# The attention output is turned and divided in 32x32 blocks on VectorE in place of TensorE

**Trace summary.** How to read it: one execution, slowest core, us unless ns; L and a number is a source line. 1 busy time by engine, 2 the same in 40 slices (tenths; PEclk the granted TensorE clock), 3 DMA queues, 4 the chain that set the end, 5 groups by cost and what they waited for, 6 DMA issues and landing times.

```text
span 828.5 us, 27918 instructions
## 1 busy us (share of the span) xinstructions
PE 764.4 (92%) x8512; PEld 551.3 (67%) x8512; DVE 570.9 (69%) x1830; ACT 436.0 (53%) x1032; POOL 488.4 (59%) x718
## 2 busy tenths in 40 slices
PE   4699999999999999999999999998249999999995
PEld 3466666666666666666666666665138888888874
DVE  4767787777877777777777777774657666666542
ACT  3266666666666666666666666655104333333331
POOL 4677677776777667777677776775342443333311
PEclk8799999999999999999999999999659999999999
DMA  5777667776677766787767877672351222222210
GB/s 172 192 188 201 178 169 194 196 202 180 168 194 197 199 192 182 208 206 216 201 185 207 211 211 202 171 189 64 152 188 46 87 79 79 77 77 86 86 33 8
DMA packets 101990, 129.90 MB, mean 157 GB/s; under 512 B 11725, under 2 KB 88551, under 8 KB 101416
## 3 DMA queue, kind: packets, MB, share of 16 engines
q1 hardware_dynamic: 96616, 115.96, 52.1%
q0 software_dynamic: 4480, 12.85, 5.0%
q10 hardware_dynamic: 832, 0.27, 0.2%
HBM read 93.92 MB, written 36.04 MB: 157 GB/s over the span
## 4 chain that ended last, share of the span: by engine, by line
PE 89%; DVE 3%; issue 3%; POOL 2%; DMA 1%; ACT 0%; ACTq 0%; POOLq 0%; DVEq 0%
PE ps L1445 12%; PE ps L1465 11%; PE ps L1235 10%; PE ps L1200 10%; PE ps L1194 9%; PE ps L1251 9%; PE ps L1265 8%; PE ps L1174 5%; PE ps L1286 4%; PE ps L1314 4%; PE ps L1300 2%; PE ps L1289 1%; PE ps L1430 1%; PE ps L1185 1%; PE ps L1307 1%
## 5 line engine op out<-in xcount | busy, mean ns | idle before, releaser
L903 ACT ACTIVATE arena_b<-ps 128x448 f32<-128x448 f32 (+1 forms) x384 | 194.0, 540 | 120.2 <-PE ps L1194 87.4
L1642 DVE CUSTOM_DVE_ANT_0 arena_w<-ps,arena_w 112x375 bf16<-112x375 f32 x256 | 140.2, 548 | 77.5 <-PE ps L1174 72.6
L1642 DVE CUSTOM_DVE_ANT_0 arena_b<-ps,arena_w 112x375 bf16<-112x375 f32 x256 | 139.7, 546 | 0.0
L1200 PE MATMUL ps<-arena_b,arena_w 128*128 128x448 bf16 x384 | 131.4, 357 | 0.4 <-DVE arena_b L1653 0.4
L1194 PE MATMUL ps<-arena_b 128*128 128x224 f16 x768 | 131.7, 260 | 0.0
L1061 ACT ACTIVATE arena_b<-ps,b_sb 128x256 f32<-128x256 f32 (+1 forms) x168 | 63.1, 437 | 128.8 <-PE ps L1445 128.8
L1445 PE MATMUL ps<-arena_b,w_parts 128*128 128x256 f16 (+1 forms) x1008 | 107.4, 257 | 2.1 <-DVE arena_b L1878 1.6
L837 POOL DMA_INDIRECT arena_b<-rows,arena_b x35 | 36.3, 1036 | 111.9 <-DVE arena_b L1909 82.9
L1194 PEld LDWEIGHTS ps<-arena_b 128*128 128x128 f16 x768 | 72.5, 98 | 42.4 <-issue 6.1
L678 POOL TENSOR_TENSOR arena_w<-arena_w 128x448 f16<-128x448 f16 x64 | 65.7, 1047 | 59.0 <-ACT arena_w L928 58.9
L1445 PEld LDWEIGHTS ps<-arena_b,w_parts 128*128 x1008 | 88.5, 97 | 17.0 <-issue 4.2
(11 more groups left out here) (212 smaller groups left out, 1257.3 us busy)
## 6 DMA issues: line engine op xcount, KB each, us to landing
arena_b<-k_spill SPq DMA_DIRECT2D x128, 192.0 KB, 3.9
arena_b<-in_L_ffn_W SPq DMA_DIRECT2D x64, 256.0 KB, 4.6
arena_b<-q_spill SPq DMA_DIRECT2D x128, 112.0 KB, 4.3
k_spill<-arena_b SPq DMA_DIRECT2D x32, 384.0 KB, 2.5
arena_b<-in_ctx SPq DMA_DIRECT2D x32, 375.0 KB, 5.0
arena_w<-in_x SPq DMA_DIRECT2D x64, 112.0 KB, 4.7
q_spill<-arena_w SPq DMA_DIRECT2D x32, 224.0 KB, 2.1
rows<-arena_w SPq DMA_DIRECT2D x32, 224.0 KB, 2.3
```

The lines of the kernel that those rows point to most:

```text
L903: nc.scalar.activation(probsT[u % PROB_BUFFERS][0:n], scoreT_bank[c][0:n, 0:QUAD * T], ACT.Exp, scale=1.0 / SCALE_SCORES).then_inc(probs_r ...
L1200: return pe.matmul(scoreT_bank[c][:, 0:QUAD * T], mask_keys[:, quad, c, :], max_rows[par].rearrange("p h t -> p (h t)"), start=start, stop ...
L1642: nc.vector.tensor_tensor_reduce(out=masked_scores[r % 2], in0=shared_bank[r][0:T, 0:S], in1=mask_bias, scale=-1.0, scalar=3.4e38, op0=ALU ...
```

**Timings so far.**

| what | value |
|---|---|
| time, median of 3 runs | 830.5 us (829.02 to 830.7) |
| profiled execution: its own time, and its span | 830.29 us, 828.5 us |
| busy share of the span: TensorE, its weight load | 92%, 67% |
| busy share: VectorE, ScalarE, GpSimd | 69%, 53%, 59% |
| chain of waits that ended last, TensorE's part | 89% |
| the same line of two steps, first start to next (TensorE, 300.57 and 317.57 us) | 17.0 us |
| granted TensorE clock, mean | 0.967 |
| DMA | 129.90 MB, mean 157 GB/s |

**Reference program.**

```python
# attention of one batch; q comes from layernorm(x), k and v from ctx
qh, kh, vh = split_heads(q @ wq_w + wq_b), split_heads(k @ wk_w + wk_b), split_heads(v @ wv_w + wv_b)
attn = softmax(qh @ kh.T / sqrt(16) + mask * -1e9)
out = merge_heads(attn @ vh)              # (T, 256)
x = x + out @ wo_w + wo_b
# experts
xn = rmsnorm(layernorm(x)) * rms_w
scores = softmax(xn @ gate_w.T); e = argmax(scores)
x = x + max(scores) * (silu(xn @ W1[e] + b1[e]) @ W2[e] + b2[e])
```

**Modification.** The P.V result is turned straight out of PSUM inside 32x32 blocks by VectorE, divided there in that layout, and turned in blocks again into the operand of the output projection. TensorE's two sets of turns and ScalarE's two copies are gone. In the block layout the heads come in another order, so the rows of the output weight and of the values' bias are laid out in that order ahead of the launch. VectorE's first turn stands behind the maxima of the first quad and ahead of the keys; the division and the second turn stand behind the maxima of the second quad and the keys.

```diff
@@ -262,9 +262,9 @@
         masked_scores = [carve("ab"[i], T, (S + 1) // 2).bitcast(BF16)[:, 0:S] for i in range(2)]
         maxima = carve("a", T, P)
         max_rows = [carve("a", P, QUAD * T // 2).bitcast(BF16).rearrange("p (h t) -> p h t", h=QUAD) for _ in range(2)]
-        oT = carve("b", P, 4, T)
-        rden = carve("a", T, H)
-        att = carve("b", T, D)
+        heads = carve("b", P, 2, QUADS * T // 64, 32)
+        rden = carve("a", P, 2, QUADS * T // 64)
+        att = carve("b", P, QUADS * T // 64, 2, DH)
         attT = carve("b", P, DT, T)
         st1 = carve("b", T, 6)
         mv1 = carve("b", T, 2)
@@ -421,12 +421,10 @@
         scoresT_ready = sem("scoresT_ready")
         probs_ready = sem("probs_ready")
         pv_done = sem("pv_done")
-        out_copied = sem("out_copied")
-        heads_ready = sem("heads_ready")
+        heads_turned = sem("heads_turned")
         rden_ready = sem("rden_ready")
         att_ready = sem("att_ready")
-        attT_ready = sem("attT_ready")
-        attT_copied = sem("attT_copied")
+        attT_turned = sem("attT_turned")
         wo_ready = sem("wo_ready")
         x1_ready = sem("x1_ready")
         rows_spilled = [sem("rows_spilled0"), sem("rows_spilled1")]
@@ -944,26 +942,12 @@
                                      bank[0:n, (c % 2) * D:(c % 2 + 1) * D].rearrange("p (h d) -> p h d", h=H),
                                      ACT.Copy, scale=1.0 / SCALE_V).then_inc(values_copied, 1)
 
-            def copy_heads(st):
-                b = st.batch(2)
-                act.wait_ge(pv_done, QUADS * (b + 1))
-                wait_count(act, heads_ready, b)
-                nc.scalar.activation(oT, out_bank[:, 0:4 * T].rearrange("p (g t) -> p g t", g=4),
-                                     ACT.Copy).then_inc(out_copied, 1)
-
             def copy_queries_in(b):
                 act.wait_ge(xnT_ready, b + 1)
                 wait_count(act, queries_ready, b)
                 nc.scalar.activation(xnT, proj_bank[1][:, 0:DT * T].rearrange("p (j t) -> p j t", j=DT),
                                      ACT.Copy).then_inc(xnT_copied, 1)
 
-            def copy_attention(st):
-                b = st.batch(2)
-                act.wait_ge(attT_ready, b + 1)
-                wait_count(act, wo_ready, b)
-                nc.scalar.activation(attT, tail_bank[:, 0:DT * T].rearrange("p (j t) -> p j t", j=DT),
-                                     ACT.Copy).then_inc(attT_copied, 1)
-
             def copy_factor(st):
                 b = st.batch(3)
                 wait_apart(act, ln2_rstd, b + 1, act_passed)
@@ -971,8 +955,6 @@
 
             def step(st):
 
-                if st.exists(2):
-                    copy_heads(st)
                 if st.exists(1):
                     exponentials(st, 0, (0, 1))
                 if st.exists(-1):
@@ -986,8 +968,6 @@
                     exponentials(st, 1, (0, 1, 2))
                 if st.exists(-1):
                     keys_high(st.batch(-1), st.parity(-1), 1)
-                if st.exists(2):
-                    copy_attention(st)
                 if st.exists(0):
                     copy_values(st.batch(0), st.parity(0), 1)
 
@@ -1151,15 +1131,11 @@
                     pe.wait_ge(values_copied, CHUNKS * b + 1)
                     if st.exists(-1):
                         pe.wait_ge(k_low_ready, DT * (b + 1) + 1)
-                    if st.exists(2):
-                        pe.wait_ge(att_ready, st.batch(2) + 1)
                 elif quad == 2:
 
                     pe.wait_ge(values_copied, CHUNKS * b + 2)
                     if st.exists(-1):
                         pe.wait_ge(k_low_ready, DT * (b + 2))
-                    if st.exists(2):
-                        pe.wait_ge(attT_copied, st.batch(2) + 1)
                 else:
 
                     if st.exists(-1):
@@ -1227,7 +1203,7 @@
                 if quad == 0:
                     pe.wait_ge(values_copied, CHUNKS * (b + 1))
 
-                    wait_count(pe, out_copied, b)
+                    wait_count(pe, heads_turned, b)
                 for c in range(CHUNKS):
                     n, u = ROWS[c], CHUNKS * quad + c
                     pe.wait_ge(probs_ready, UNITS * b + u + 1)
@@ -1290,26 +1266,11 @@
                                    start=k == 0, stop=k == DT - 1)
                 mm.then_inc(queries_ready, 1)
 
-            def transpose_heads(st):
-                b = st.batch(2)
-                bank_free(st, 0, 2)
-                wait_count(pe, x1_ready, b)
-                wait_count(pe, gate_added, b)
-                pe.wait_ge(out_copied, b + 1)
-                for g in range(4):
-                    mm = pe.transpose(tail_bank[0:T, g * P:(g + 1) * P], oT[:, g, :], ident[:, :])
-                mm.then_inc(heads_ready, 1)
-
-            def transpose_attention(st):
-                bank_free(st, 1, 2)
-                pe.wait_ge(att_ready, st.batch(2) + 1)
-                for j in range(DT):
-                    mm = pe.transpose(tail_bank[:, j * T:(j + 1) * T], att[:, j * P:(j + 1) * P], ident[0:T, 0:T])
-                mm.then_inc(attT_ready, 1)
-
             def project_attention(st):
                 bank_free(st, 2, 2)
-                pe.wait_ge(attT_copied, st.batch(2) + 1)
+                wait_count(pe, x1_ready, st.batch(2))
+                wait_count(pe, gate_added, st.batch(2))
+                pe.wait_ge(attT_turned, st.batch(2) + 1)
                 for j in range(DT):
                     mm = pe.matmul(tail_bank[0:T, 0:WO_COLS], attT[:, j, :], wo_sb[:, j, :],
                                    start=j == 0, stop=j == DT - 1)
@@ -1330,8 +1291,6 @@
                     project_keys(st, 0)
                 if st.exists(1):
                     scores_transposed(st, 0, (2,))
-                if st.exists(2):
-                    transpose_heads(st)
                 if st.exists(0):
                     project_values(st, 0)
                 if st.exists(1):
@@ -1345,8 +1304,6 @@
                     scores_transposed(st, 1, (1, 2))
                 if st.exists(-1):
                     project_keys(st, 1)
-                if st.exists(2):
-                    transpose_attention(st)
                 if st.exists(0):
                     project_values(st, 1)
                 if st.exists(1):
@@ -1660,15 +1617,26 @@
                 nc.vector.tensor_scalar(row_tile[par][:, 0:D], row_tile[par][:, D:], mv2[:, 0:1], ln2, ALU.subtract,
                                         ALU.mult).then_inc(centred_ready, 1)
 
+            def turn_heads(st):
+
+                b = st.batch(2)
+                dve.wait_ge(pv_done, QUADS * (b + 1))
+                nc.vector.transpose(heads.rearrange("p s k w -> p (s k w)"), out_bank[:, 0:QUADS * T]
+                                    ).then_inc(heads_turned, 1)
+
             def divide_heads(st):
+
                 b = st.batch(2)
-                heads = tail_bank[0:T, :].rearrange("p (h w) -> p h w", w=32)
-                dve.wait_ge(heads_ready, b + 1)
-                nc.vector.reciprocal(rden, heads[:, :, DH]).then_inc(rden_ready, 1)
+                dve.wait_ge(heads_turned, b + 1)
+                nc.vector.reciprocal(rden, heads[:, :, :, DH]).then_inc(rden_ready, 1)
                 dve.wait_ge(rden_ready, b + 1)
-                nc.vector.tensor_tensor(att.rearrange("p (h d) -> p h d", h=H), heads[:, :, 0:DH],
-                                        rden.unsqueeze(2).to_broadcast([T, H, DH]), ALU.mult
+                nc.vector.tensor_tensor(att.rearrange("p k s d -> p s k d"), heads[:, :, :, 0:DH],
+                                        rden.unsqueeze(3).to_broadcast([P, 2, QUADS * T // 64, DH]), ALU.mult
                                         ).then_inc(att_ready, 1)
+                dve.wait_ge(att_ready, b + 1)
+                wait_count(dve, wo_ready, b)
+                nc.vector.transpose(attT.rearrange("p j t -> p (j t)"), att.rearrange("p k s d -> p (k s d)")
+                                    ).then_inc(attT_turned, 1)
 
             def add_residual(st):
                 b, par = st.batch(2), st.parity(2)
@@ -1693,12 +1661,12 @@
                 if not st.in_loop and st.base == 0:
                     keys_low(0, 0, 1, scoreT_bank[0])
                     scale_masks()
+                if st.exists(2):
+                    turn_heads(st)
                 if st.exists(-2):
                     queries_stats(st.batch(-2), st.parity(-2), st.half(-2))
                 if st.exists(-1):
                     keys_low(st.batch(-1), st.parity(-1), 0)
-                if st.exists(2):
-                    divide_heads(st)
 
                 if st.exists(0):
                     row_maxima(st, 1)
@@ -1709,6 +1677,8 @@
                     centre(st)
                 if st.exists(-1):
                     keys_low(st.batch(-1), st.parity(-1), 1)
+                if st.exists(2):
+                    divide_heads(st)
 
                 if st.exists(0):
```

(7 more changed lines are left out.)

**Predicted.** The prediction took TensorE in the attention loop as the bound: 0.65 us a batch gained, 0.15 us given back, so 0.5 us times 32 = 16 us. Likeliest was 814 us, range 808 to 824 us.

**Outcome.** Change in run time: -1.6%.

| what | before | after |
|---|---|---|
| time, median | 830.6 us | 816.8 us (816.35 to 818.31) |
| span of the profiled execution | 828.5 us | 816.6 us |
| one batch in the loop, mean of 23 | 17.23 us | 16.64 us |

The ratio is 0.9836 (95% interval 0.9816 to 0.9856): the change makes the kernel 1.6% faster, 13.8 us of the 20.8 us that TensorE's turns had taken.

A forecast was written before the change was run, and what follows sets the result against it.

The forecast's parts named there:

- TensorE's time: Attention loop: six matrix turns leave TensorE, 0.43 + 0.22 = 0.65 us a batch, 20.8 us over 32 batches.
- Nothing for ScalarE's copies: Two ScalarE copies (0.54 and 0.35 us) go too; ScalarE is about half busy, so no gain counted.
- VectorE's new work fits in its idle time: About 0.85 us more a batch on VectorE; most fits in 1.02 and 1.20 us idle ahead of its row maxima.
- The batch of 17.0 us: Attention loop before the change: a batch takes 17.0 us, with TensorE's matmuls filling nine tenths or more of nearly every slice.
- The give-back of 0.15 us a batch: Loop: taken off the gain for the first turn pushing back the keys' low part, and jitter in the second stretch.
- The way to the other side that was named: VectorE's SBUF operations held by GpSimd, or slow turn: batch loses 1 us, gains 0.65; about 842 us; chance of slower 0.09.

**Why the prediction was right in the main and 2.8 us too low.**

The main cause of the outcome is TensorE's time. The attention loop was bound by TensorE, and six turns of each batch left it: four of the P.V result (0.43 us from their start to the next matmul) and two of the divided heads (0.22 us), 0.65 us a batch, 20.8 us for 32 batches. With VectorE's new work left out, putting TensorE's six turns back raised the time from 813.8 to 830.8 us, which is 17.0 us (18.3 us by the ratios to the kernel before, measured beside each), and that kernel was as fast as the one before (ratio 1.0006, interval 0.9993 to 1.0019). The loop of 23 batches in these two kernels, without and with TensorE's turns (stretch, its length, busy time and count of TensorE, its weight load, VectorE, ScalarE and GpSimd, granted clock, DMA share, GB/s):

```profile
105.65:490.41 384.76, 376.00 (x4536) 246.62 (x4532) 286.38 (x1035) 236.43 (x553) 286.41 (x414) 1.00 0.76 202
107.17:504.15 396.98, 390.74 (x4673) 259.86 (x4669) 287.62 (x1035) 239.18 (x553) 285.24 (x414) 1.00 0.74 196
```

TensorE's busy time grew by 14.7 us, 0.64 us a batch, as the prediction priced it. The loop grew by 12.2 us, 0.53 us a batch, since in every second step a part of the turns' time filled a wait for VectorE.

Nothing for ScalarE's copies: right. The kernel just named lacks these copies, the hand-overs between engines that went with them and VectorE's old reciprocal and product (0.67 us a batch), and has the time of the kernel before, so that none of them showed in it.

VectorE's new work fits in its idle time: right in the loop. It was forecast at 0.85 us more a batch. Measured: 0.64 + 0.23 + 0.39 + 0.41 us come and 0.25 + 0.42 us go, 1.0 us more; VectorE's busy time in the loop grew by 0.49 us a batch alone, as another instruction of it, the centring told of below, became shorter. Leaving all of the new work out made the kernel 3.0 us faster (813.8 us against 816.8), none of it in the loop (a batch there took 16.73 us and not 16.64), and moving one instruction made it 4.0 us faster (812.8 us) with all of the work still in.

The batch of 17.0 us, which the prediction read from one pair of rows, is every second one: the others took 17.45 us, and the mean of the loop was 17.23 us. Nothing in its sum hangs on that.

The give-back of 0.15 us a batch, 4.8 us in all, is the term that was wrong in place and size: 7.0 us were given back (20.8 - 13.8). It was put on the first turn, which pushes the low part of the keys towards the scores of the second quad (a quad is four heads), and on jitter. The push cost nothing: in every second step these scores start 4.82 us behind the start of the step (TensorE's turn of the row maxima), where it was 5.26 us, the full 0.44 us earlier. That the forecast came within 2.8 us of the time is in this part luck, as 4.8 us were put down for a loss that didn't come, beside 7.0 us lost elsewhere. What was given back lies mainly in two other places.

First, in the hand-over, the stretch between the last scores and the routing. In the last step but one VectorE's list now has the centring (it takes the mean off the rows of a finished batch and scales them by a factor that GpSimd makes) ahead of the division, where before the division stood ahead. GpSimd comes to that factor only when it is through with the constants for the routing, and has it at 568.63 us. GpSimd's last instruction ahead of the centring, in the trace after:

```profile
568.07 0.56 POOL L700 TENSOR_TENSOR arena_b<-arena_b,arena_w 112x1 f32<-112x1 f32 x1
```

VectorE at that time (start us, duration us, engine, line, operation, and in brackets the idle time and its releaser):

```profile
563.38 0.65 DVE L1624 STREAM_TRANSPOSE arena_b<-ps 128x448 f32<-128x448 f32 x1 [1.83 <-PE ps L1211]
568.66 0.41 DVE L1617 TENSOR_SCALAR arena_w<-arena_w,arena_b 112x256 f32<-112x256 f32 x1 [4.63 <-POOL arena_b L700]
568.99 0.23 DVE L1631 RECIPROCAL arena_w<-arena_b 128x14 f32<-128x14 f32 x1
569.26 0.39 DVE L1633 TENSOR_TENSOR arena_b<-arena_b,arena_w 128x224 f32<-128x224 f32 x1
569.69 0.41 DVE L1638 STREAM_TRANSPOSE arena_b<-arena_b 128x224 f32<-128x224 f32 x1
572.35 0.42 DVE L1646 TENSOR_TENSOR arena_w<-ps,arena_w 112x256 f32<-112x256 f32 x1 [2.26 <-PE ps L1275]
```

And TensorE:

```profile
562.17 1.14 PE L1211 MATMUL ps<-arena_b 128*17 128x112 f32 x24
570.24 2.07 PE L1275 MATMUL ps<-arena_w,arena_b 128*112 128x264 f32 x4 [6.93 <-DVE arena_b L1638]
```

The turned P.V result lies ready from 564.03 us, but reciprocal, product and second turn stand behind the centring at 568.66 us, and TensorE idles 6.93 us for the last output projection. That takes 2.07 us, at a granted clock of 0.50, in place of the 1.06 us of an earlier one at 1.00. In the trace before, the centring waited for GpSimd as well, until 585.87 us, but the projection was done by 585.27 us and the residual addition followed 0.33 us behind the start of the centring. The hand-over grew by 3.45 us; with the centring behind the division in this one step it was 19.58 us in place of 22.83, TensorE idled 2.02 us ahead of that projection, which took 1.11 us at a granted clock of 1.00, and the kernel took 812.8 us. The prediction looked at steps of the loop alone, and no order of the end.

Second, in every second step of the loop the row maxima of the third quad start right behind the second turn, and TensorE's query projection waits for the first of them: 0.1 us more than before, some 1.6 us over 16 batches. In VectorE's timeline after:

```profile
316.03 0.41 DVE L1638 STREAM_TRANSPOSE arena_b<-arena_b 128x224 f32<-128x224 f32 x1
316.51 0.55 DVE L1599 CUSTOM_DVE_ANT_0 arena_w<-ps,arena_w 112x375 bf16<-112x375 f32 x1
```

And in that of TensorE's weight load, with the wait in brackets:

```profile
317.12 0.19 PEld L1262 LDWEIGHTS ps<-arena_w 128*128 128x128 f32 x1 [0.30 <-DVE arena_b L1599]
```

With the centring moved behind these maxima in every step this 0.10 us was gone; the kernel took 812.9 us, no better than with the one step mended, as a centring then ran into three GpSimd operations early in the loop.

Besides, the turns of the last two batches lie in the hand-over, which GpSimd's constants bound already: it took 19.38 us before, 19.46 us with neither TensorE's turns nor VectorE's new work and 19.37 us with TensorE's turns alone. So 1.3 of the 20.8 us (2 x 0.65) were never to be had.

The sum with these terms is 20.8 - 1.3 - 3.45 - 1.6 = 14.5 us, where 13.8 us was measured and 16 us forecast. The rest is small and in part not settled. In the profiled execution, the slowest of the four, the opening gave 0.6 us where three batches' turns are 1.95 us, which no run explains. The last four batches gave 3.3 us where their turns are 2.6 us: in the last of them TensorE waited twice for VectorE before (0.89 and 0.90 us) and once after (0.89 us). Routing and experts, which the change doesn't touch, took 0.8 and 1.1 us longer. In the experts that is the clock: in the first four stretches of 2 us TensorE was granted 0.50, 0.50, 0.57 and 1.00 after, and in the first three 0.50, 0.57 and 1.00 before, and its busy time for the same 1914 matmuls grew by 1.1 us. With the centring moved the two took 26.4 and 211.9 us, about as before (26.5 and 212.2 us).

The way to the other side that was named, VectorE's operations between SBUF tiles held up by GpSimd, exists, and this kernel escapes it by timing. In these traces a VectorE operation that starts during one of GpSimd's large operations ends behind it where it would have been through earlier: the centring (one SBUF tile in, one out) 0.14 to 0.16 us behind, the product (two SBUF tiles in) 0.24 to 0.26 us behind. The Trainium skill, "SBUF — State Buffer", section "Who interferes with whom", says that VectorE contends with a GpSimd instruction that reads SBUF when it has two SBUF inputs, and with GpSimd when it runs in a mode that uses two ports, and that the one that comes second is blocked entirely. The traces agree: in the kernel with both TensorE's turns and VectorE's new work the product took 1.25 to 1.94 us in the 18 steps of the loop in which it started during one of GpSimd's operations, and 0.39 us in the four in which it started ahead of one. The centring before, in the loop (shortest, median and longest in ns):

```profile
L1660 DVE TENSOR_SCALAR arena_w<-arena_w,arena_b x25: 559/919/1050, 115.4 to 528.5; 112x256 f32<-112x256 f32 x25
```

And after:

```profile
L1617 DVE TENSOR_SCALAR arena_w<-arena_w,arena_b x25: 406/409/530, 114.4 to 513.3; 112x256 f32<-112x256 f32 x25
```

So the shorter step even freed the centring: before, it started 0.2 to 0.7 us behind the start of one of GpSimd's operations of 1.09 us, and now it starts when one has 0.22 us left, ahead of the next. The product starts where 0.1 to 0.3 us of one is left, and takes 0.43 us in the median. With TensorE's turns back beside all of VectorE's work the phases met, the product took up to 1.94 us and the centring 1.2, and the kernel took 863.8 us; with the product alone exchanged for a turn of one tile, 843.1 us.

**What to carry to other kernels.**

Work that leaves the bounding engine is worth about its time from the start of its group to the next one's, if the engine that takes it has idle time in the same stretch; here that time was 20.8 us, putting it back alone cost 17 to 18 us, and 13.8 us were gained. Then go through every place where the new instruction stands in that engine's list, the last steps of a pipeline too: an instruction that waits for a third engine holds all that stands behind it. A VectorE operation with two SBUF inputs beside a busy GpSimd has a duration that hangs on the phase: a change of 0.65 us a batch on TensorE took the product from 0.39 us to up to 1.94 us, and a batch from 16.64 to 18.7 us.

**What the runs showed of the hardware that was not expected.**

VectorE can lose to several GpSimd operations one after the other: a product of 0.39 us lasted 1.89 us across two, a centring of 0.41 us lasted 2.32 us across three. VectorE's turns were never held: in the kernel with a turn in place of the product 25 of the 64 turns of 224 columns lay wholly inside a GpSimd operation and took 0.41 us like the rest, and the turn of 448 columns from PSUM took 0.64 or 0.65 us in every kernel that has it. And when VectorE was held, TensorE's idle time was sometimes followed by a lower clock, but not as a rule: in the kernel with both sets of work the granted clock fell to near 0.5 behind idle times of 1.41 and 1.59 us and stayed at 1.00 behind one of 1.65 us.
